# Attention with keys on partitions: maxima found one image ahead

**Profiler page.** One profiled execution on the slowest core, in us unless ns is written; L12 is line 12 of the kernel. 1 busy time (PEld: TensorE's weight loads), 2 busy tenths in 40 slices (PEclk: granted clock), 3 DMA queues, 4 the chain that ended last, 5 costly groups with the idle time before them and its releaser, 6 DMA issues.

```text
span 687.5 us, 14066 instructions
## 1 busy us (share of the span) xinstructions
PE 536.7 (78%) x3928; PEld 446.7 (65%) x3928; DVE 414.6 (60%) x1603; ACT 292.5 (43%) x938; POOL 216.8 (32%) x226
## 2 busy tenths in 40 slices
PE   1879898779975299999268888869788942999990
PEld 1657777568754189998246677658577731889980
DVE  7555655563657456666667565684674574656666
ACT  1335534334530166664145454544353300666640
POOL 0550020225235334444124300050441453344440
PEclk9969859665965599999699688996785555999995
DMA  5414999980121112221504300020100011121216
GB/s 164 138 47 67 140 135 123 145 143 25 34 52 44 46 49 61 59 61 29 168 1 125 106 1 2 1 61 7 58 16 1 17 35 47 52 60 58 62 34 184
DMA packets 75167, 45.72 MB, mean 66 GB/s; under 512 B 22839, under 2 KB 68796, under 8 KB 74980
## 3 DMA queue, kind: packets, MB, share of 16 engines
q1 hardware_dynamic: 70564, 36.41, 26.8%
q0 software_dynamic: 4544, 8.54, 3.6%
HBM read 25.78 MB, written 19.96 MB: 67 GB/s over the span
## 4 chain that ended last, share of the span: by engine, by line
PE 54%; DVE 17%; DMA 9%; SPq 8%; issue 5%; POOL 3%; ACT 2%; DVEq 0%; POOLq 0%; ACTq 0%
PE bank L508 7%; PE bank L683 6%; PE bank L446 6%; SPq L312 6%; PE bank L490 5%; PE bank L470 4%; PE bank L448 4%; PE bank L672 4%; PE bank L447 4%; DMA e_raw<-L_ffn_W 3%; PE bank L685 2%; DVE xn L965 2%; PE bank L464 2%; DVE x_tokens L878 2%; DMA expert_results<-ysb,dest_i 2%
## 5 line engine op out<-in xcount | busy, mean ns | idle before, releaser
L741 ACT ACTIVATE probs<-bank,negmax 128x128 f32<-128x128 f32 (+1 forms) x256 | 96.7, 383 | 171.0 <-DVE negmax L1072 169.4
L1072 DVE TENSOR_REDUCE negmax<-bank 128x2 f32<-128x256 f32 (+1 forms) x128 | 59.1, 462 | 116.8 <-PE bank L470 116.7
L414 POOL DMA_INDIRECT routed_rows<-xn,slots x64 | 61.7, 964 | 180.2 <-DVE slots L1015 164.8
L425 POOL DMA_INDIRECT expert_results<-ysb,dest_i x78 | 76.6, 983 | 116.0 <-DVE ysb L1186 112.7
L1023 DVE TENSOR_TENSOR hTl<-bank,hTh 128x512 fp32r<-128x512 f32 x78 | 53.9, 691 | 58.3 <-ACT hTh L793 56.9
L490 PE MATMUL bank<-cst,probs 128*88 128x128 f32 (+1 forms) x384 | 80.8, 332 | 4.5 <-ACT pT L750 2.1
L683 PE MATMUL bank<-w,hTh 128*128 x312 | 82.4, 341 | 0.8 <-DVE hTl L1023 0.4
L508 PE MATMUL bank<-pT,v 88*32 88x128 f32 (+1 forms) x768 | 67.7, 323 | 7.2 <-ACT pT L750 6.9
L391 POOL TENSOR_TENSOR e_raw<-e_raw,e_row 128x512 f32<-128x512 f32 x16 | 20.5, 1278 | 157.1 <-DMA e_raw<-L_ffn_W 157.0
L685 PE MATMUL bank<-w,hTl 128*128 x312 | 69.5, 223 | 0.0
L786 ACT ACTIVATE work<-bank 128x512 f32<-128x512 f32 x78 | 46.6, 597 | 38.3 <-PE bank L448 38.2
(11 more groups left out here) (172 smaller groups left out, 1254.1 us busy)
## 6 DMA issues: line engine op xcount, KB each, us to landing
routed_rows<-blank SPq DMA_DIRECT2D x3, 2773.5 KB, 24.8
xin<-routed_rows SPq DMA_DIRECT2D x78, 64.5 KB
e_raw<-L_ffn_W SPq DMA_DIRECT2D x16, 256.0 KB
e_raw<-L_ffn_W SPq DMA_DIRECT2D x16, 224.0 KB
e_row<-L_ffn_W SPq DMA_DIRECT2D x16, 224.0 KB
e_raw<-expert_results SPq DMA_DIRECT2D x8, 256.0 KB, 4.1
work<-expert_results SPq DMA_DIRECT2D x8, 256.0 KB, 5.7
expert_results<-ysb,dest_i POOLq DMA_INDIRECT x78
```

The source lines that it names most:

```text
L414: nc.gpsimd.indirect_dma_start(xs_dram, bass.IndirectOffsetOnAxis(slots[:, 2 * n + b, k:k + 1], 0), xn2[:, n % 4, b, k, :], None).then_inc ...
L425: nc.gpsimd.indirect_dma_start(y_dram, bass.IndirectOffsetOnAxis(dest_i[:, p:p + 1], 0), ysb[:, p, :], None, bounds_check=last_result, oob ...
L741: last = nc.scalar.activation(probs[:, U % 2, hg, 0:kw], bank[U % 3][:, hg * kw:(hg + 1) * kw], ACT.Exp, bias=negmax[:, U % 4, hg:hg + 1], ...
L1072: nc.vector.tensor_reduce(negmax[:, U % 4, :], bank[U % 3][:, 0:2 * kw].rearrange("p (g k) -> p g k", g=2), AX.X, ALU.max, negate=True).th ...
```

**Old kernel.**

| | before |
|---|---|
| median of three runs | 696.52 us (683.91 to 696.57) |
| profiled execution: its time, its span | 689.43 us, 687.5 us |
| busy: TensorE matmul, weight load | 536.7 us (78%), 446.7 us (65%) |
| busy: VectorE, ScalarE, GpSimd | 414.6 us (60%), 292.5 us (43%), 216.8 us (32%) |
| mean granted TensorE clock over the span | 0.799 |
| from 60 to 170 us (attention, layer 0): TensorE busy, clock | 94.14 of 110 us, 0.73 |
| the same: VectorE, ScalarE busy | 60.83 us, 47.10 us |
| chain that ended last | TensorE 54%, VectorE 17%, DMA 9%, SyncE's queue 8% |

**Computes.**

```python
# layer 0: attention along each image row of 16 tokens, 8 heads of 16
attn = einsum('bhnqd,bhnkd->bhnqk', q, k) * scale; attn = softmax(attn, axis=-1)
out = einsum('bhnqk,bhnkd->bhnqd', attn, v);       x = x + (out @ w_proj + b_proj)
# layer 1: each query attends to a clamped 7 x 7 window of its 16 x 16 image
scores = where(mask, einsum('bnse,bnte->bnst', q, k) * scale, finfo.min)
attn = softmax(scores, axis=-1)
out = einsum('bnst,bnte->bnse', attn, v);          x = x + out @ w_out.T
# behind each attention
t = t + sum over the top 2 experts of gate * (act(ln(t) @ W1[e] + b1[e]) @ W2[e] + b2[e])
```

**Modification.** Each image now gets a first pass that only finds maxima, one step ahead of its scores. For it the mask (query classes times mask rows, 32 rows each) and one product of q with the high part of k are written with queries on partitions to bank 0 or 1, and VectorE puts the negated maxima beside the class columns in a constant (`maxima`). Two transposes and a copy by ScalarE turn these, so that `max_t` holds for each query its negated maxima of two heads and its classes. The scores proper have keys on partitions: one matmul of mask rows with `max_t` adds maximum and mask, two add the parts of k. ScalarE's exponential, without bias or accumulator, writes `pT`, which the value matmuls read as it is. The values have a column of ones, whose output is the sum. A job is now one head with two chunks of 128 keys, each with 128 queries (layer 0) or 176 (layer 1). The products for q, k and v are two images ahead, in rings of three, the pipeline has one step more at its start, and the warming matmuls within units are gone.

```diff
-WARM_UNIT = ((2, 1, 1, 1, 3, 3, 3, 3), (0,) * UNITS)
-ACT_COPIES = ((1, 3, 5, 7), (1, 2, 3, 5, 7))
+MAX_AT = (0, 2, 3, 5)
+STARTS = SIDE - KERNEL + 1
+RING = 3
+PT_RING = 4
...
-        parts[f"pen{layer}"] = np.tile(pen.reshape(32, -1), (ROWS, 1))
-        parts[f"ind{layer}"] = np.tile(ind.reshape(32, -1), (ROWS, 1))
+        classes, rows = np.zeros((32, 2 * P)), np.zeros((32, 2, 2 * P))
+        rows[0, 0], rows[1, 1] = 1, 1
+        if layer == 0:
+            for j in range(P // SIDE):
+                classes[2 + j] = tok % P // SIDE == j
+                rows[2 + j] = np.where(tok % P // SIDE == j, 0, BIG)[None, :]
+        else:
+            for axis, pos in enumerate((tok // SIDE, tok % SIDE)):
+                for j in range(STARTS):
+                    classes[2 + STARTS * axis + j] = np.clip(pos - KERNEL // 2, 0, SIDE - KERNEL) == j
+                    rows[2 + STARTS * axis + j] = np.where((pos >= j) & (pos < j + KERNEL), 0, BIG)[None, :]
+        parts[f"classes{layer}"] = np.tile(classes, (ROWS, 1))
+        parts[f"rows{layer}"] = np.tile(rows.reshape(32, -1), (ROWS, 1))
+        by_query = classes.T.reshape(2, P, 1, 32).transpose(1, 0, 2, 3)
+        parts[f"maxima{layer}"] = np.tile(by_query, (1, 1, ROWS, 1)).reshape(P, -1)
...
+                def maxima_scores(n, i):
+
+                    if i == 0:
+                        pe.wait_ge(s["qs"], n + 1)
+                        pe.wait_ge(s["kh"], n + 1)
+                        if n >= 1:
+                            pe.wait_ge(s["max_c"], n)
+                    if 8 * n + 2 * i > 0:
+                        pe.wait_ge(s["max"], 8 * n + 2 * i)
+                    b = i // 2
+                    keys = slice(K0[l][b], K0[l][b] + kw)
+                    for w in range(2):
+                        g = row_group(2 * (i % 2) + w)
+                        nc.tensor.matmul(bank[w][:, 0:2 * kw], classes[l][g, b * P:(b + 1) * P], mask_rows[l][g, :, keys],
+                                         start=True, stop=False, skip_group_check=True)
+                    for hg in range(2):
+                        for w in range(2):
+                            g = row_group(2 * (i % 2) + w)
+                            last = nc.tensor.matmul(bank[w][:, hg * kw:(hg + 1) * kw], qs[g, n % RING, hg, b * P:(b + 1) * P],
+                                                    kh[g, n % RING, hg, keys], start=False, stop=True, skip_group_check=True)
+                            if hg == 1:
+                                last.then_inc(s["score"], 1)
+
+                def turn_maxima(n):
+
+                    pe.wait_ge(s["max"], 8 * n + 8)
+                    for b in range(2):
+                        last = nc.tensor.transpose(bank[0][:, b * P:(b + 1) * P], maxima[l][:, b].rearrange("p r k -> p (r k)"), ident)
+                    last.then_inc(s["max_t"], 1)
...
+                def scores_t(t, i):
+
+                    if i == 0:
                         pe.wait_ge(s["kl"], t + 1)
-                    for w in pair:
-                        if 8 * t + w >= 3:
-                            pe.wait_ge(s["exp"], 8 * t + w - 2)
-                        at = bank[(8 * t + w) % 3]
-                        keep_warm(at[:, 2 * kw:512], WARM_UNIT[l][w])
-                        nc.tensor.matmul(at[:, 0:2 * kw], pen[l][:, b, :], ind[l][:, b, :], start=True, stop=False,
-                                         skip_group_check=True)
-                    for hg in range(2):
-                        for kk in (kh, kl):
-                            for w in pair:
-                                g = slice(32 * (w % 4), 32 * (w % 4) + 32)
-                                last = nc.tensor.matmul(bank[(8 * t + w) % 3][:, hg * kw:(hg + 1) * kw],
-                                                        qs[g, t % 2, hg, b * P:(b + 1) * P],
-                                                        kk[g, t % 2, hg, K0[l][b]:K0[l][b] + kw], start=False,
-                                                        stop=(kk is kl), skip_group_check=True)
-                                if hg == 1 and kk is kl:
-                                    last.then_inc(s["score"], 1)
+                        pe.wait_ge(s["max_c"], t + 1)
+                    jobs = (2 * i, 2 * i + 1)
+                    for j in jobs:
+                        if 8 * t + j >= 3:
+                            pe.wait_ge(s["exp"], 8 * t + j - 2)
+                    for c in range(2):
+                        keys, at = slice(c * P, (c + 1) * P), slice(Q0[l][c], Q0[l][c] + qw)
+                        for part in range(3):
+                            for j in jobs:
+                                hg, r = head(j)
+                                g = row_group(r)
+                                left = (mask_rows[l][g, hg, keys], kh[g, t % RING, hg, keys], kl[g, t % RING, hg, keys])[part]
+                                right = max_t[g, t % 2, at] if part == 0 else qs[g, t % RING, hg, at]
+                                last = nc.tensor.matmul(bank[2 + (8 * t + j) % 3][:, c * qw:(c + 1) * qw], left, right,
+                                                        start=(part == 0), stop=(part == 2), skip_group_check=True)
+                                if c == 1 and part == 2:
+                                    last.then_inc(s["score_t"], 1)
 
                 def keep_warm(dst, n):
 
...
+                def values(t, i):
+
+                    jobs = (2 * i, 2 * i + 1)
+                    pe.wait_ge(s["exp"], 8 * t + 2 * i + 2)
+                    if i == 0:
...
+                        for j in jobs:
+                            hg, r = head(j)
+                            at = hg * 2 * P + Q0[l][c]
+                            last = nc.tensor.matmul(bank[5][row_group(r), at:at + qw], v[:, t % RING, c, j, :],
+                                                    pT[:, j % PT_RING, c * qw:(c + 1) * qw], start=(c == 0 or l == 0), stop=(c == 1 or l == 0),
+                                                    skip_group_check=True)
+                            if c == 1:
+                                last.then_inc(s["pv"], 1)
...
-                        if 0 <= 8 * t + u - 2 < 8 * IMAGES:
-                            probs_t(8 * t + u - 2)
+                        if u == 7 and E(t + 1):
+                            turn_maxima(t + 1)
                         if E(t) and u % 2 == 0:
-                            scores(t, u)
-                        if u % 2 == 0 and 0 <= 8 * t + u - 4 < 8 * IMAGES:
-                            values(8 * t + u - 4)
+                            scores_t(t, u // 2)
+                        if E(t + 1) and u in MAX_AT:
+                            maxima_scores(t + 1, MAX_AT.index(u))
+                        if u == 0 and E(t - 1):
+                            values(t - 1, 3)
+                        elif u in (2, 4, 6) and E(t):
+                            values(t, u // 2 - 1)
...
-                            act.wait_ge(s["t1"], t + 2)
+                        if u == 0 and E(t):
+                            act.wait_ge(s["max_t"], t + 1)
+                            nc.scalar.copy(max_t[:, t % 2, :], bank[0][:, 0:2 * P]).then_inc(s["max_c"], 1)
...
                             act.wait_ge(s["t2"], z - 2)
                             nc.scalar.copy(x2T[:], bank[7][:, 2 * P:4 * P]).then_inc(s["x2t"], 1)
-                        if E(t):
-                            act.wait_ge(s["max"], U + 1)
-                            if U >= 2:
-                                act.wait_ge(s["prob_t"], U - 1)
-                            for hg in range(2):
-                                last = nc.scalar.activation(probs[:, U % 2, hg, 0:kw], bank[U % 3][:, hg * kw:(hg + 1) * kw],
-                                                            ACT.Exp, bias=negmax[:, U % 4, hg:hg + 1], scale=1.0,
-                                                            accum_out=sums[:, t % 2, b, 4 * hg + r:4 * hg + r + 1])
-                            last.then_inc(s["exp"], 1)
-                        W = U - 2
-                        if W % UNITS in ACT_COPIES[l] and 0 <= W < 8 * IMAGES:
-                            act.wait_ge(s["prob_t"], W + 1)
...
-                                           bank[6][0:kc, 0:2 * nch * P].rearrange("p (a d) -> p a d", d=DH)).then_inc(s["vs"], 1)
+                        if u % 2 == 0 and E(t):
+                            for j in (u, u + 1):
+                                J = 8 * t + j
+                                act.wait_ge(s["score_t"], J + 1)
+                                if J >= PT_RING:
+                                    act.wait_ge(s["pv"], J - PT_RING + 1)
+                                nc.scalar.activation(pT[:, J % PT_RING, 0:2 * qw], bank[2 + J % 3][:, 0:2 * qw], ACT.Exp)\
+                                  .then_inc(s["exp"], 1)
...
-            nc.vector.memset(v[:].rearrange("p a c h d -> p (a c h d)"), 0.0)
```

(122 more changed lines are left out.)

84 lines of the change are left out of this document (25 added, 59 removed).

**Forecast.** TensorE was taken to bound both attention stages. From 696.5 us, 18 (layer 0), 22 (layer 1) and 12 (shorter chain) were subtracted and 12 added for filling, giving 656 us, range 630 to 690.

**Outcome.** Run time went up by 3.6%.

The changed kernel takes 709.99 us (median of four, 704.44 to 718.24) where the kernel before takes 690.21 us (four as well, 682.77 to 696.57). The ratio is 1.036 (95% interval 1.023 to 1.050): slower. Medians here are of all executions of a kernel, while ratios compare only its quicker ones, so the two can differ by a per cent.

A forecast was written before the change was run, and what follows sets the result against it.

The forecast's parts named there:

- TensorE bounds attention: Both attention stages: TensorE is the limit, busy 127.75 of 150 us between 385 and 535 us, at clock 0.76.
- which work goes and comes: Both layers: warming matmuls and transposes of probabilities go, scores and maxima are added; net -2.3 and -2.8 us an image.
- waits get shorter: Chain from maximum over exponential, transpose and copy to values: shorter, with half the ScalarE activations; 12 us saved.
- removed matmuls were priced as time saved: Both attention stages: matmuls priced as busy time over count; 18 us saved in layer 0, 22 us in layer 1.
- The sum: Whole kernel: 696.5 - 18 - 22 - 12 + 12 = 656 us.
- a score product that was priced at 0.17: Layer 0 scores and masks of maxima: 0.17 us each, 32 more of them adding 5.4 us an image.
- the sum had TensorE save 18: Layer 0 attention: net -2.3 us an image, -18 us for eight images.
- the additional filling step: Pipeline start of each layer: one more step of about 10 us, partly work brought forward, charged 6 us a layer.
- The strongest rival of the prediction: Both attention stages: clock falls from 0.76 to 0.62, adding 63 us, about 720 us; slower by over 2% had chance 0.09.

**Why the prediction was wrong.**

The prediction was 656 us, 40 us faster; the kernel got 20 us slower.

**Right: TensorE bounds attention, which work goes and comes, and that waits get shorter.** In the changed kernel TensorE is busy in 169 of 185 us and 167 of 185 us of the two attention stages, and the counts of matmuls are the forecast ones. 12 us were to come from shorter waits; the time in which TensorE stands still, stages and third filling step together, fell by 14 us. How much of that the shorter chain gave isn't shown, as a slower TensorE also waits less.

**Wrong, the step that failed: removed matmuls were priced as time saved, at a clock that was taken to stay near 0.76.** The sum took 40 us of TensorE work off the two stages. Instead TensorE was busy for 32 us longer over stages and third filling step. The granted clock fell from 0.77 in both stages to 0.50 in layer 0 and 0.56 in layer 1, and each product left cost more: 0.21 us for a score product that was priced at 0.17. That is the main cause of the slower kernel. For layer 1 the runs also show what lowered the clock: the transposes of the probabilities, which the change removes as useless load, had kept it up. With as many such matmuls put back into the changed kernel, with nothing reading them, the clock of layer 1 went from 0.56 to 0.81, and the stage took 186 us for 185 with 44.2 us more work in it. With 248 of the 384 taken out of the kernel before, the clock of layer 1 went from 0.77 to 0.60 and the kernel took 713.5 us for 691.6. By estimate, 186 less 44.2, about 142 us, is what the stage of layer 1 would take if the clock stayed at 0.81 without them, against 205 us before, of which some 9 us are now done in the filling step. No run shows such a clock without the load: the work was saved, and the clock took most of it back. Nor is putting them back a gain as a whole: that kernel took 727.95 us, the changed one 709.99.

**Layer 0 is explained in part, and most of the miss lies there.** Its stage took 185 us for 178, and by estimate 14 us more than before with the 7 us of work that moved into the filling step, where the sum had TensorE save 18. The clock fell from 0.77 to 0.50, and the transposes put back raised it only to 0.58; with half of them taken out of the kernel before it was 0.69. The kernel before also had 128 warming matmuls in layer 0 and penalties on all 128 rows. The warming matmuls put back alone left the clock of layer 0 at 0.50 and the kernel at 733 us; the masks of the maxima put on 128 rows gave 0.52 and 731 us. In the kernel before, penalties on 32 rows lowered the clock only from 0.77 to 0.73 in both layers and cost 24.5 us, but most of that in layer 0 by less overlap of penalties and scores (82.7 us for 59.7) and not by a longer single product. Without the warming matmuls the clock of layer 0 was 0.67, in a run whose times spread too far for a verdict. Several of the removed parts may act together there; all of them put back at once was not tried, and the cause in layer 0 stays open to that extent.

**About right: the additional filling step.** The prediction charged 6 us a layer, 12 in all, because part of a step of about 10 us was work brought forward. (The two turns that it was read from lie at 337 and 349 us, so that step took 12 us.) The added step lasts 15 us in layer 0 (25 to 40 us) and 16 us in layer 1 (372 to 388 us), 31 in all, of which 15.6 us of TensorE's time are products and maxima that the stages then don't do; by estimate it costs about 15 us. Image 0 goes alone through its products, its eight maxima, a transpose and a copy; the step also repeats the eight warming matmuls of a filling step, 3.4 and 3.5 us. What no term of the sum holds is about 5 us that the span grew outside the attention stages and their filling.

**The strongest rival of the prediction had the direction and near enough the time, in part by luck.** It had the clock fall to 0.62, for want of the warming matmuls and by more waits, and gave 720 us; the fall was deeper and the time 710 us. Of its two reasons, the missing warming matmuls aren't enough: put back, they left the clock at 0.50. More waits weren't it either, as TensorE stood still for less time than before. The transposes it didn't name. Slower by over 2% was given a chance of 0.09, although the profile before shows a clock that keeps changing its level, and nothing in it showed what raised it.

The Trainium skill (TensorE: Matmul & The Clock Gate, Part 1 and "Why this matters for your kernels") has the clock rise with sustained activity and fall after idle gaps, and advises to keep TensorE busy. The trace agrees with the two levels and with falls behind pauses, but busy time does not tell which level holds: from 61 to 100 us of the changed kernel TensorE is busy 38.45 of 39 us at 0.50. The Trainium skill (TensorE: Matmul & The Clock Gate, Part 4) says of transpose mode that full clock "doesn't engage" for it. The transposing matmuls here are fp32 data times an identity and stand in the profile as MATMUL; whether they run in that mode no run shows. They did the reverse: with them put back the clock of layer 1 was 0.81 for 0.56.

**What to carry to other kernels.**

Before matmuls are counted as saved, look at the granted clock of the stage: where it goes up and down between its two levels, the matmuls that seem to be load may be what raises it, and the test is to take them out alone, or to put as many unread ones in. Price what remains at the lower clock as well, and see whether the change still wins. A step more in the filling of a pipeline costs its latency in each layer less the work that it brings forward: here 31 us, of which about 16 us of TensorE's time were such work. When a stage gets shorter, look whether work only moved out of it. And when a run costs the time that a theory forecast, look whether it costs it where and how the theory says: with penalties on 32 rows the time was the forecast one, and the clock wasn't the main reason.

**What the runs showed of the hardware.**

- TensorE can stay at the lower clock while it is all but continuously busy: 38.45 of 39 us, and 169 of 185 us, busy at 0.50 in layer 0 of the changed kernel.
- Fewer matmuls can take more time: 248 transposes less in the kernel before, 22 us more. Which matmuls counts as well as how many: put into layer 0 of the changed kernel, 128 warming matmuls (128 rows, 32 columns of weights, 256 columns moved) left the clock at 0.50, and 128 transposing ones (128 rows, 128 columns of weights, 128 moved) raised it to 0.58; 256 transposing ones in layer 1 raised it from 0.56 to 0.81.
- The mean clock of one kernel differs between executions: 0.789 to 0.821 over 14 executions of the kernel before, with times from 680.7 to 700.5 us. One profile of a stage is weak evidence for a small change of the clock.
- Matmuls on 32 rows, issued in pairs on different row groups, overlap: a mask of 256 columns cost 0.28 us on 32 rows and 0.37 us on 128 rows, both at about the lower clock. The Trainium skill (TensorE: Matmul & The Clock Gate, Part 3) says that such matmuls run concurrently, which agrees. Yet in the kernel before, the same step from 128 to 32 rows for the penalties made the kernel 24.5 us slower: in layer 0 a penalty went from 0.32 to 0.46 us, and the scores behind it from 39.5 to 53.0 us for as many products of about the same length. Why they overlap less there is not shown.
